# Split products on TensorE: the order of their three terms, and where the wait for the low half stands

### Which function is being tuned?

```python
# layer 0, per item
self_feat = concat(x, q) @ W_self.T + b_self
for d in range(2):                       # two directions of the adjacency
    qh, kh = self_feat @ Wq[d].T + bq[d], self_feat[:20] @ Wk[d].T + bk[d]
    w = softmax(where(mask, qh . kh / 4, NEG) + label_bias)
    output += (w @ self_feat[:20]) @ Wout[d] + bout[d]
x = x + relu(output)
# layer 1, per item: 16 heads of 16, rotary q and k
nx = rmsnorm(x) * w * (1 + scale) + shift
x = x + softmax(q k' / 4) v @ wo + bo
nx = rmsnorm(x) * w2 * (1 + scale2) + shift2
x = x + (gelu(nx @ w_gate) * (nx @ w_up)) @ w_down
```

### What does the change do?

The helper `product` first issues, for all chunks, the two terms that use the activation's high half, then calls `low()`, which waits for the low half, and then issues the third term. `FED` is for products in which the activation is the moving operand, `HELD` for those in which it is the stationary one. The wait ahead of the product is now for the high half. The sum over the ones (`rsum`) is treated in the same way. The diff shows each kind once; `q0`, `v`, `wo` and `gate`/`up` (`hidden`) change as the ones shown do, with `selfh_ok`, `nxh_ok`, `ah_ok` and `nzh_ok` ahead of the product.

```diff
-            def product(dst, lhs, rhs, ks, first_=True, last_=True, **kw):
-
-                for n, k in enumerate(ks):
-                    for m, (a, c) in enumerate(((0, 0), (0, 1), (1, 0))):
-                        ins = pe.matmul(dst, lhs(a, k), rhs(c, k), start=first_ and n == 0 and m == 0,
-                                        stop=last_ and n == len(ks) - 1 and m == 2, **kw)
+            def product(dst, lhs, rhs, ks, halves, low, first_=True, last_=True, **kw):
+                high_, low_ = halves
+                todo = [(k, at) for k in ks for at in high_] + [(k, low_) for k in ks]
+                for n, (k, (a, c)) in enumerate(todo):
+                    if n == 2 * len(ks):
+                        low()
+                    ins = pe.matmul(dst, lhs(a, k), rhs(c, k), start=first_ and n == 0, stop=last_ and n == len(todo) - 1, **kw)
                 return ins
+            FED, HELD = (((0, 0), (1, 0)), (0, 1)), (((0, 0), (0, 1)), (1, 0))
...
             def rsum(b):
-                pe.wait_ge(xl_ok.sem, xl_ok.at(b))
+                pe.wait_ge(xh_ok.sem, xh_ok.at(b))
...
                 for a in range(2):
+                    if a:
+                        pe.wait_ge(xl_ok.sem, xl_ok.at(b))
                     for k in range(KC):
...
             def selfm(o):
                 def step(b):
-                    pe.wait_ge(xl_ok.sem, xl_ok.at(b))
+                    pe.wait_ge(xh_ok.sem, xh_ok.at(b))
...
-                            lambda a, k: splx[:, a, k, :], range(KC)).then_inc(self_ps.sem, 1)
+                            lambda a, k: splx[:, a, k, :], range(KC), FED, lambda: pe.wait_ge(xl_ok.sem, xl_ok.at(b))).then_inc(self_ps.sem, 1)
...
             def qk(c):
...
-                    pe.wait_ge(nxl_ok.sem, nxl_ok.at(b))
+                    pe.wait_ge(nxh_ok.sem, nxh_ok.at(b))
...
-                            range(KC)).then_inc(qk_ps.sem, 1)
+                            range(KC), HELD, lambda: pe.wait_ge(nxl_ok.sem, nxl_ok.at(b))).then_inc(qk_ps.sem, 1)
...
             def down(j, c):
...
-                    pe.wait_ge(hl_ok.sem, hl_ok.at(b, j + 1))
+                    pe.wait_ge(hh_ok.sem, hh_ok.at(b, j + 1))
...
-                            lambda a, i: w(a, W_D, 2 * j + i, D, 0, D), range(2), first_=j == 0 and c == 0, last_=j == NJ - 1,
+                            lambda a, i: w(a, W_D, 2 * j + i, D, 0, D), range(2), HELD, lambda: pe.wait_ge(hl_ok.sem, hl_ok.at(b, j + 1)), first_=j == 0 and c == 0, last_=j == NJ - 1,
```

More of the change, by code:

```diff
@@ L1588, in step @@
                         pe.wait_ge(kblk_ok.sem, kblk_ok.at(b))
-                    pe.wait_ge(selfl_ok.sem, selfl_ok.at(b))
+                    pe.wait_ge(selfh_ok.sem, selfh_ok.at(b))
                     if b == 0:
@@ L1592, in step @@
                     product(ps[:, BANK["q0"][d], o * S:(o + 1) * S], lambda a, k: w(a, W_Q0 + d * 2 * D, k, D, o * P, (o + 1) * P),
-                            lambda a, k: splx[:, a, k, :], range(KC)).then_inc(q0_ps.sem, 1)
+                            lambda a, k: splx[:, a, k, :], range(KC), FED, lambda: pe.wait_ge(selfl_ok.sem, selfl_ok.at(b))).then_inc(q0_ps.sem, 1)
                 return step
@@ L1674, in step @@
                     product(ps[:, BANK["v"], c * D:(c + 1) * D], lambda a, k: sply[:, a, k, c * P:(c + 1) * P],
-                            lambda a, k: w(a, W_V, k, D, 0, D), range(KC)).then_inc(v_ps.sem, 1)
+                            lambda a, k: w(a, W_V, k, D, 0, D), range(KC), HELD, lambda: pe.wait_ge(nxl_ok.sem, nxl_ok.at(b))).then_inc(v_ps.sem, 1)
                 return step
@@ L1762, in step @@
                         pe.wait_ge(gelu_ok.sem, gelu_ok.at(b - 1))
-                    pe.wait_ge(al_ok.sem, al_ok.at(b))
+                    pe.wait_ge(ah_ok.sem, ah_ok.at(b))
                     if b == 0:
@@ L1766, in step @@
                     product(ps[:, BANK["wo"], c * D:(c + 1) * D], lambda a, k: spla[:, a, k, c * P:(c + 1) * P],
-                            lambda a, k: w(a, W_O, k, D, 0, D), range(KC)).then_inc(wo_ps.sem, 1)
+                            lambda a, k: w(a, W_O, k, D, 0, D), range(KC), HELD, lambda: pe.wait_ge(al_ok.sem, al_ok.at(b))).then_inc(wo_ps.sem, 1)
                 return step
@@ L1783, in step @@
                         pe.wait_ge(used_before.sem, used_before.at(b))
-                    pe.wait_ge(nzl_ok.sem, nzl_ok.at(b))
+                    pe.wait_ge(nzh_ok.sem, nzh_ok.at(b))
                     if b == 0:
@@ L1788, in step @@
                     product(ps[:, BANK[name], i * S:(i + 1) * S], lambda a, k: w(a, base, k, FF, n * P, (n + 1) * P),
-                            lambda a, k: splz[:, a, k, :], range(KC)).then_inc(signal.sem, 1)
+                            lambda a, k: splz[:, a, k, :], range(KC), FED, lambda: pe.wait_ge(nzl_ok.sem, nzl_ok.at(b))).then_inc(signal.sem, 1)
                 return step
```

### Where does the old version spend its time?

How to read it: one execution, slowest core, us unless ns; L and a number is a source line. 1 busy time by engine, 2 the same in 40 slices (tenths; PEclk the granted TensorE clock), 3 DMA queues, 4 the chain that set the end, 5 groups by cost and what they waited for, 6 DMA issues and landing times. The chain is left out here.

```text
span 543.5 us, 10140 instructions
## 1 busy us (share of the span) xinstructions
PE 487.7 (90%) x3893; PEld 424.9 (78%) x3893; DVE 343.3 (63%) x612; ACT 250.3 (46%) x489; POOL 186.7 (34%) x170
## 2 busy tenths in 40 slices
PE   7978877888999899998999899989997998899887
PEld 7877776665899679967996799769976986697786
DVE  4865788685867686668766875787565843460211
ACT  2371341264437642763366336734663455327331
POOL 2074334154235323542354234422442240211022
PEclk9967998899999999999999999999999999889999
DMA  8460390009102720254024502370027006400000
GB/s 264 168 220 21 127 216 2 1 22 226 23 3 74 173 42 2 75 150 65 2 76 129 85 1 75 104 112 1 23 92 123 1 4 153 62 1 3 21 1 22
DMA packets 33424, 40.26 MB, mean 74 GB/s; under 512 B 3168, under 2 KB 28256, under 8 KB 33120
## 3 DMA queue, kind: packets, MB, share of 16 engines
q1 hardware_dynamic: 33376, 39.61, 29.5%
HBM read 28.85 MB, written 10.49 MB: 72 GB/s over the span
## 5 line engine op out<-in xcount | busy, mean ns | idle before, releaser
L1491 PE MATMUL ps<-splz,wh 128*128 128x256 f32 x512 | 99.2, 289 | 0.9 <-POOL splz L409 0.8
L1178 DVE TENSOR_REDUCE nm<-ps 128x2 f32<-128x512 f32 x128 | 84.4, 686 | 24.0 <-PE ps L1698 23.8
L687 ACT ACTIVATE ya<-ps 128x512 f32<-128x512 f32 x128 | 71.8, 597 | 31.6 <-PE ps L1722 29.8
L1491 PEld LDWEIGHTS ps<-splz,wh 128*128 128x128 f32 x512 | 81.2, 195 | 3.4 <-issue 3.3
L409 POOL TENSOR_TENSOR hs<-g,hs 128x512 fp32r<-128x512 f32 x32 | 41.3, 1292 | 98.4 <-ACT hs L745 98.4
L1491 PE MATMUL ps<-splz,wl 128*128 128x256 f32 x256 | 73.3, 286 | 0.0
L1698 PE MATMUL ps<-kst,qst 96*128 96x256 f32 x256 | 54.6, 313 | 6.3 <-DVE nm L1178 2.7
L1491 PE MATMUL ps<-wh,hs 128*128 128x256 f32 x256 | 54.3, 284 | 0.5 <-POOL hs L409 0.5
L1722 PE MATMUL ps<-qst,kst 100*128 100x256 f32 x256 | 49.5, 303 | 2.7 <-ACT ya L687 2.1
L1491 PEld LDWEIGHTS ps<-splz,wl 128*128 128x128 f32 x256 | 49.8, 195 | 0.0
L1698 PEld LDWEIGHTS ps<-kst,qst 96*128 96x128 f32 x256 | 40.0, 199 | 12.3 <-DVE nm L1178 6.7
(11 more groups left out here) (139 smaller groups left out, 994.0 us busy)
## 6 DMA issues: line engine op xcount, KB each, us to landing
qk_d<-ya SPq DMA_DIRECT2D x16, 512.0 KB, 3.3
qst<-qk_d SPq DMA_DIRECT2D x24, 256.0 KB, 5.5
kst<-qk_d SPq DMA_DIRECT2D x48, 128.0 KB, 6.5
adjD<-adj SPq DMA_DIRECT2D x8, 440.0 KB, 4.5
ya<-wall SPq DMA_DIRECT2D x12, 256.0 KB, 7.0
xT<-xt SPq DMA_DIRECT2D x8, 256.0 KB, 3.0
x_add<-x SPq DMA_DIRECT2D x8, 256.0 KB, 2.9
result<-xr SPq DMA_DIRECT2D x8, 256.0 KB, 2.2
```

The costliest lines, as they stand in the source:

```text
L687: act.activation(ex[:, h % EXR], ps[:, h % 2].rearrange("p (c s) -> p c s", c=TC), ACT.Exp, scale=SCALE).then_inc(ex_ok.sem, 1)
L1178: dve.tensor_reduce(nm[:, :, h], ps[:, h % 2].rearrange("p (c s) -> p c s", c=TC), AX.X, ALU.max, negate=True).then_inc(mx_ok.sem, 1)
L1491: ins = pe.matmul(dst, lhs(a, k), rhs(c, k), start=first_ and n == 0 and m == 0, stop=last_ and n == len(ks) - 1 and m == 2, **kw)
```

### How long did it take before?

| quantity | value |
|---|---|
| device time, median of 3 | 545.64 us (543.8 to 551.11) |
| the profiled execution, its own time | 545.3 us |
| its span in the trace | 543.5 us |
| mean granted clock of TensorE in it | 0.969 |
| TensorE (PE) busy | 487.7 us, 3893 matmuls |
| VectorE (DVE) busy | 343.3 us |
| ScalarE (ACT) busy | 250.3 us |
| GpSimd (POOL) busy | 186.7 us |

### Did it help?

New time over old: 0.993, so faster.

| | before | after |
|---|---|---|
| device time, median of 20 runs each | 545.26 us (542.88 to 552.18) | 541.68 us (539.71 to 545.14) |
| ratio, 95% interval | | 0.993 (0.9912 to 0.9949) |
| span of the profiled execution | 543.5 us | 540.0 us |
| granted clock of TensorE in it | 0.969 | 0.965 |

The change made the kernel 0.7% faster, 3.8 us by the ratio (2.8 to 4.8 us), which is within the 2% called the same. The ratios in this document leave out runs more than 1.5% above the fastest of their kernel, and they are not the quotients of the medians.

What follows compares the result with a forecast made beforehand. TensorE, busy 90% of the span and running in one fixed order, was taken as the bound. Nine low-half waits at 0.48 us give at most 4.3 us, taken as 2.7 us after give-back: 545.6 - 2.7 = 542.9 us, range 539.0 to 546.5 us.

Steps and rivals of the forecast that it cites:

- The mechanism: In every product, TensorE does the four high-term matmuls before asking for the low half, removing only idle time ahead of held products.
- one guess: In the middle of the run, part of the at most 4.3 us is given back (1.6 us), leaving 2.7 us.
- 9 waits for low halves: TensorE's waits: 5.7 us in 7 for the attention output, 0.8 us for the second norm, 0.5 us for the hidden activations.
- The worth of one: At each low-half wait, four matmuls 0.12 us apart hide at most 0.48 us; nine waits make 4.3 us at most.
- the step that failed: In the middle of the run, score matmuls wait for VectorE and ScalarE anyway, so part of the 4.3 us is lost.
- The added waits: 296 waits in the midst of products, 37 for each item, nearly all met on arrival; products after met waits keep the step.
- The rival: Each wait within an accumulation drains the pipeline, costing 0.16 us, 47 us in all, giving 593 us; slower by over 2%: 0.03.

### Why was the prediction right, and where its sum was not?

The change lets TensorE do the four matmuls that need only an activation's high half before it waits for the low half. It was forecast at 542.9 us, -2.7 us; measured were 541.68 us and a ratio of 0.993 (0.9912 to 0.9949), -3.8 us. The side holds, and the time lies well within the range; the forecast gain of 2.7 us is just under the interval. The mechanism was right as well, but the sum took one guess, how much the middle of the run gives back (1.6 of 4.3 us), and this guess was wrong. What the traces account for is 2.3 us, 2.2 in the drain (the last three items) and 0.1 in the rounds; that the forecast lies between this and the 3.8 us measured is in part luck.

**Main cause.** TensorE no longer stands idle for the low halves in the last three items, where nothing else is ready to take its place. With the new order and all the new waits kept, but the wait for the low half put back ahead of each product, the kernel took 546.98 us, ratio to before 1.0016 (0.9993 to 1.0039). With the change in items 5 to 7 alone it took 541.93 us (ratio 0.9899, 0.9842 to 0.9956), and its drain, from the last addition of item 4 to that of item 7, took 132.7 us, as with the whole change, against 136.1 us before (1.0 us of this difference goes with TensorE's clock, as told below). In the full rounds the change gave 0.02 us each.

**Which waits.** The prediction counted 9 waits for low halves (5.7 + 0.8 + 0.5 = 7.0 us). That was right: 0.4 us of them are left in the table of waits. Seven are the attention output's, and with the change in that product alone the kernel took 543.11 us (ratio 0.9962, 0.9933 to 0.9991), its drain 133.8 us.

**The worth of one.** It was taken as 4 x 0.12 = 0.48 us. In the last item it was 0.55 us: the matmul behind the wait also starts sooner, 0.06 us after the low half is written, where the first matmul of a product started 0.16 us after. The step of 0.12 us itself held. The Trainium skill, TensorE: Matmul & The Clock Gate, section "Wait — 56ns, not 53.3ns?", gives N / 2.4 GHz and about 2.5 ns from start to start for matmuls back to back at the full clock; for 256 columns that is an estimate of 109 ns. The 120 ns of this trace exceed it by a tenth.

**The middle, the step that failed.** The prediction said that in the middle of the run "a part is given back", as the score matmuls wait for VectorE and ScalarE. All of it was: the period of a round went from 56.05 to 56.03 us, though in each of the four middle items a wait of 0.8 us, worth 0.54 us, had gone. Nor were the scores the place. VectorE takes up the attention output's product behind three adjacency operations of 2.9 us in all; the product came 0.54 us sooner, VectorE's addition did not (304.28 and 304.12 us, in a trace that is 0.17 us ahead), and TensorE waited 0.23 us at the transposes of the second norm, where it had not waited. With those operations left out the round of the kernel before was 55.93 us, only 0.12 us shorter, and that of the changed kernel 55.63 us: two chains met at that point, and each hid the gain of the other.

**The drain.** Five of the nine waits lie there: three of the attention output, two of the last item. They give 5 x 0.54 = 2.7 us. Of this a later wait took back a part, the one for the transfer of item 7's stacked keys. Before and after:

```profile
468.77 0.71 PE L1698 MATMUL ps<-kst,qst 96*128 96x256 f32 x4 [0.65 <-DMA kst<-qk_d]
...
467.77 0.71 PE L1706 MATMUL ps<-kst,qst 96*128 96x256 f32 x4 [1.11 <-DMA kst<-qk_d]
```

The matmuls on ones just ahead of it start 1.47 us earlier than before (465.34 to 463.87 us), this matmul only 1.00 us earlier: 0.47 us are lost, which leaves 2.2 us.

The two traces differ by 3.4 us. Of the other 1.2 us, 0.2 us arise in item 5, with the clock at 1.00 in both, and no cause is shown for them. The larger part, 1.0 us, arises in item 6 and goes with TensorE's clock. Stretches of 1 us (stretch, its length, busy us and instructions of PE, PEld, DVE, ACT and POOL, granted clock, DMA share, GB/s) in the kernel before:

```profile
476.00:477.00 1.00, 1.00 (x7) 1.00 (x6) 0.49 (x1) 0.60 (x1) 0.00 (x0) 0.50 0.00 0
...
478.00:479.00 1.00, 1.00 (x7) 1.00 (x7) 0.00 (x0) 0.00 (x0) 0.00 (x0) 0.57 0.00 0
```

and in the kernel after:

```profile
472.00:473.00 1.00, 1.00 (x7) 1.00 (x7) 0.48 (x1) 0.99 (x1) 0.00 (x0) 0.65 0.00 0
...
476.00:477.00 1.00, 1.00 (x11) 1.00 (x10) 0.11 (x1) 0.00 (x0) 0.00 (x0) 1.00 0.00 0
```

After a stretch in which TensorE often stood idle (461 to 472 us) its clock falls to the lower level, 1.2 GHz, and it stays there until about 479 us before, but only until 476 us after: 7 and 11 matmuls in the 1 us from 476 on. That moved the trace after by another 1.6 us, of which the wait for a transfer of stacked queries took back 0.6 us (0.25 us before, 0.89 us after).

Is this 1.0 us a gain of the change? The kernel that keeps the old waits for the low halves (with the new order and the added waits) answers it. From the cast of item 6's second norm to its last addition, in the kernel before, in the kernel after, and in that one:

```profile
471.23 0.43 DVE L955 CAST splz<-g 128x512 fp32r<-128x512 f32 x1
502.70 0.69 DVE L1234 TENSOR_TENSOR xr<-ps,x 128x512 f32<-128x512 f32 x1 [10.28 <-PE ps L1491]
...
470.18 0.42 DVE L955 CAST splz<-g 128x512 fp32r<-128x512 f32 x1
500.71 0.69 DVE L1234 TENSOR_TENSOR xr<-ps,x 128x512 f32<-128x512 f32 x1 [10.92 <-PE ps L1495]
...
472.85 0.43 DVE L955 CAST splz<-g 128x512 fp32r<-128x512 f32 x1
503.13 0.69 DVE L1234 TENSOR_TENSOR xr<-ps,x 128x512 f32<-128x512 f32 x1 [10.28 <-PE ps L1495]
```

That is 31.47 us before, 30.53 us after, and 30.28 us with the old waits and a low stretch that was short as well (474 to 478 us). The kernel before without the adjacency operations, with a low stretch from 475 to 480 us, took 30.28 us too (474.29 to 504.57 us). So no early start is needed for the shorter time: the 31.47 us go with the long low stretch of that one trace, and nothing shows the 1.0 us to be a gain of the change. A long one does not always cost as much: with the change in items 5 to 7 alone the clock was low from 469 to 477 us, and the same way took 30.29 us. Part of that stretch fell on score matmuls that wait for VectorE anyway, so what a low stretch costs hangs on where it falls. Whether the change moves or shortens it as a rule is open.

Over the runs the clock does not explain the gain: its mean was 0.9641 in 31 runs of the kernel before and 0.9627 in 20 of the changed one, and the runs at 0.965 or more took 544.35 us in the mean (16 runs) and 540.37 us (9 runs), 4.0 us apart. So the accounted 2.3 us is less than what the runs show (2.8 to 4.8 us), and at least 0.5 us of it has no cause shown.

**The added waits.** The prediction held that 296 waits in the midst of accumulations cost nothing, as matmuls kept their step across product borders with met waits. The kernel that had all of them and no early start took 546.98 us, ratio 1.0016 with an interval up to 1.0039, and its rounds kept the period of 56.05 us. The rival, a drained pipeline at each for 47 us in all, fell.

### What carries over to other kernels?

Splitting one wait into two, so that work whose operands are there goes first, cost nothing that could be seen here, but it is worth little more than the work moved ahead (here 4 matmuls, 0.5 us, of waits of 0.5 to 1.2 us). In a pipeline of fixed orders ask of each saved wait who reads that product, and what stands ahead of the reader: if the period of the full rounds is set by two chains that meet, shortening one gives nothing. The gain is then found in the drain, where fewer items overlap and little else stands between a wait and the end, so count the waits there by themselves.

### What did the runs show of the hardware?

TensorE's clock goes with about half of what differs from run to run. Over 31 runs of the kernel before (one more, of 552.31 us, is left out) the time and the mean granted clock, 0.956 to 0.970, go together with a correlation of -0.74, and 0.01 of mean clock goes with 3.2 us; over the 20 runs of the changed kernel it is -0.71 and 2.4 us. In the drain of the profile before there was one low stretch, 472 to 479 us; in the profile of the kernel with the new order and both waits, which does the same matmuls, there were four, near 424, 465, 475 and 523 us, of 3 to 4 us each, and its drain took 139.0 us against 136.1 us. The Trainium skill, TensorE: Matmul & The Clock Gate, section "What's actually happening", says that the same kernel meets a different number of slow matmuls from run to run. The mean clocks of the 31 runs of one kernel agree with it. A single pair of profiles can therefore be off by more than this change is worth, though the full rounds, where the clock stayed at 1.00, repeat to 0.02 us.
